# Local attention scores kept token by token: shifted by VectorE, one exponential, transposed, values summed over 64 keys per 32 tokens

**Profiler page.** The page is one execution under the profiler, slowest core; times in us unless marked ns, Lnnn a source line. Parts: engine busy times, 40 slices in busy tenths (PEclk is TensorE's granted clock), DMA queues, the critical chain, the costliest instruction groups (busy, mean ns, idle before and its releaser), DMA issues. The chain is left out here.

```text
span 1595.4 us, 41859 instructions
## 1 busy us (share of the span) xinstructions
PE 1504.4 (94%) x14000; PEld 1099.9 (69%) x14096; DVE 1159.0 (73%) x4543; ACT 973.7 (61%) x1780; POOL 935.3 (59%) x855
## 2 busy tenths in 40 slices
PE   4888849999999999999999999999999999999978
PEld 3566526777777777777777777777777777777757
DVE  5344357888888888888888888888888888888712
ACT  2666506666666666666666666666666666666641
POOL 3644445666666666666666666666666666666620
PEclk7999869999999999999999999999999999999989
DMA  6355660111111111111111111111111111111017
GB/s 189 139 173 178 231 145 29 39 42 38 38 38 38 38 41 41 39 40 38 41 41 41 41 41 41 41 41 41 41 41 41 41 41 41 55 42 42 9 60 251
DMA packets 151612, 105.10 MB, mean 66 GB/s; under 512 B 63336, under 2 KB 145688, under 8 KB 151576
## 3 DMA queue, kind: packets, MB, share of 16 engines
q1 hardware_dynamic: 150768, 104.24, 21.9%
q10 hardware_dynamic: 808, 0.42, 0.2%
HBM read 64.45 MB, written 40.16 MB: 66 GB/s over the span
## 5 line engine op out<-in xcount | busy, mean ns | idle before, releaser
L1128 POOL TENSOR_TENSOR sumxy<-xy 128x1024 f32<-128x1024 f32 x128 | 241.2, 1908 | 0.0
L1365 DVE TENSOR_REDUCE bmax<-q_bank 128x32 f32<-128x512 f32 (+3 forms) x512 | 220.4, 483 | 9.8 <-PE q_bank L1603 7.7
L1218 ACT ACTIVATE pts<-k_bank 128x512 f32<-128x512 f32 (+2 forms) x384 | 177.7, 491 | 50.1 <-PE k_bank L1639 45.6
L1462 DVE SCALAR_TENSOR_TENSOR mw<-sumxy,c,ex 128x1024 f32<-128x1024 f32 x128 | 175.5, 1391 | 3.5 <-issue 3.5
L1152 POOL TENSOR_TENSOR cw<-cw,mw 128x1024 f32<-128x1024 f32 x64 | 150.4, 2350 | 44.8 <-ACT mw L1239 42.3
L1585 PE MATMUL f_bank<-xt,wfg 128*128 128x128 f32 x1024 | 158.6, 282 | 1.8
L1585 PE MATMUL f_bank<-xt,wfu 128*128 128x128 f32 x1024 | 158.7, 277 | 0.0
L1603 PE MATMUL q_bank<-ko,qo 96*128 96x512 bf16 (+3 forms) x512 | 142.8, 306 | 11.9 <-DVE bmax L1365 10.0
L1585 PEld LDWEIGHTS f_bank<-xt,wfu 128*128 128x128 f32 x1024 | 144.5, 191 | 10.0
L1094 POOL TENSOR_TENSOR pad<-pad 128x1 f32<-128x1 f32 x32 | 6.2, 193 | 239.6 <-DVE top L1384 239.6
L1585 PEld LDWEIGHTS f_bank<-xt,wfg 128*128 128x128 f32 x1024 | 139.3, 191 | 10.3
(11 more groups left out here) (232 smaller groups left out, 3594.1 us busy)
## 6 DMA issues: line engine op xcount, KB each, us to landing
qo<-s_qs SPq DMA_DIRECT2D x192, 64.0 KB, 2.2
ko<-s_ks SPq DMA_DIRECT2D x186, 64.0 KB, 2.3
s_qs<-parts SPq DMA_DIRECT2D x8, 768.0 KB, 4.6
s_ks<-parts SPq DMA_DIRECT2D x8, 768.0 KB, 6.3
s_v<-vo SPq DMA_DIRECT2D x8, 544.0 KB, 3.0
vv<-s_v SPq DMA_DIRECT2D x32, 136.0 KB, 2.3
xin<-in_L_attn_x_dram SPq DMA_DIRECT2D x8, 512.0 KB, 9.1
s_xt<-xT SPq DMA_DIRECT2D x8, 512.0 KB, 3.1
```

The source lines that it names most:

```text
L1128: done("sum_done", g_.tensor_tensor(sumxy[:, h, :, :], xy[:, 0, h, 0:XK, None].broadcast_to([P, XK, KEYS]), xy[:, 1, h, None, :].broadcast ...
L1218: last = s.activation(pts[:, h, OFFS[j]:OFFS[j] + n], bank[:, 0:n], ACT.Exp)
L1365: last = v.tensor_reduce(bmax[:, i, h, 0:n], Q.bank(job)[:, o:o + n * BLK].rearrange("p (n j) -> p n j", j=BLK), AX.X, ALU.max)
L1462: done("mw_done", v.scalar_tensor_tensor(mw[:, h, :], sumxy[:, h, :, :].rearrange("p a b -> p (a b)"), c8[:, h, 7:8], ex[:, h % 2, :], ALU ...
```

**Starting point.**

- time, median of 3 runs: 1594.29 us (1593.24 to 1595.77)
- profiled execution: time: 1597.13 us
- profiled execution: span: 1595.4 us
- PE (matmul) busy: 1504.4 us, 94% of the span
- PEld (weight load) busy: 1099.9 us, 69%
- DVE (VectorE) busy: 1159.0 us, 73%
- ACT (ScalarE) busy: 973.7 us, 61%
- POOL (GpSimd) busy: 935.3 us, 59%
- granted TensorE clock, mean: 0.973 of full speed

**Computes.**

```python
WIN = 64
B, T, dm = x.shape          # 8, 512, 256
D = dm // H                 # 16
scale = float(np.sqrt(D))
...
wmask = (jnp.abs(pos[:, None] - pos[None, :]) <= WIN // 2) & (pos[:, None] >= pos[None, :])
logits_l = jnp.where(wmask, jnp.einsum('bhtd,bhsd->bhts', q, k) / scale, NEG)
out_l = jnp.einsum('bhts,bhsd->bhtd', jax.nn.softmax(logits_l, axis=-1), v)
gates = jax.nn.softmax(q.mean(axis=1) @ Wg + bg, axis=-1)
...
out = gates[..., 0:1] * merge(out_c) + gates[..., 1:2] * merge(out_s) + gates[..., 2:3] * merge(out_l)
return out @ Wo
```

**Change tried.** The window scores that already exist with tokens on the partitions are used for the local branch itself. VectorE takes the maxima as before and then adds their negative to the scores while it reads them out of PSUM into `wl` (`local_scores`). ScalarE takes one exponential of all of `wl`, 1024 elements per partition (`window_exp`). TensorE transposes it, two heads at a time (`local_shares`, jobs `pl0` and `pl1`, eight transposes of 128x128), ScalarE copies the result to `pT`, and `local_values` sums the values over 64 keys for each group of 32 tokens: 64 matmuls of 64 rows, 17 columns of weights and 32 moving columns. Their values come from the new tile `vw`, which holds each group's 64 keys on the partitions and is loaded by four more transfers per unit. The second score computation (`d`, `off`), its masks, `shift_l`, `shiftT`, `ptl` and `pto` are gone. The local values are now summed and transposed back during the fourth head's part of the step and normalized ahead of the next unit's local scores, instead of at the end of the step; the output tile adds the two branches in the other order.

```diff
@@ -898,12 +887,11 @@
             smax_hi = sb("smax_hi", [P, TT * HG], BF16)
             lmax = sb("lmax", [P, HG * TT])
             shift_s = sb("shift_s", [P, TT, HG, NB], BF16)
-            shift_l = sb("shift_l", [P, TT, HG, NB], BF16)
-            shiftT = sb("shiftT", [P, T], BF16)
             OFFS = [0, 512, 896, 1152]
             pts = sb("pts", [P, HG, 1280])
-            ptl = sb("ptl", [P, HG, T])
-            pto = sb("pto", [P, HG, TT - 1, 32])
+            wl = sb("wl", [P, TT, 2, 2, 64])
+            pT = sb("pT", [P, 2, T])
+            vw = sb("vw", [P, 2, T // 32, 2 * VW])
             oT = sb("oT", [P, 2, T])
             rs = sb("rs", [P, TT, HG])
             fs = sb("fs", [P, TT, HG])
...
@@ -935,10 +923,10 @@
 
 
             q_jobs = ["lc"] + [f"p{h}{k}" for h in range(HG) for k in (3, 0, 1)] + ["m0", "m1"]
-            k_jobs = ["pcT", "augco", "a0", "off"]
+            k_jobs = ["pcT", "co", "a0"]
             for h in range(HG):
-                k_jobs += [f"s{h}0", f"s{h}1", f"s{h}2"] + [f"a{h + 1}"] * (h < HG - 1) + [f"d{h}"]
-            k_jobs += ["vs", "vl", "ts", "tl"]
+                k_jobs += [f"s{h}0", f"s{h}1", f"s{h}2"] + [f"a{h + 1}"] * (h < HG - 1) + [("pl0", "pl1", "vl", "tl")[h]]
+            k_jobs += ["vs", "ts"]
 
             def ring(name, n, jobs, front=()):
...
@@ -1030,7 +1018,17 @@
                     send([(vc[:, half, :], row(s_vc, b)[g]),
                           (vv[:, half, :, :, :].rearrange("p i h d -> p i (h d)"), row(vf, b)[g]),
                           (gt[:, half, :, :].rearrange("p i n -> p (i n)"), row(s_gt, b)),
-                          (xb[:, half, :], row(tiles, b)[g])], late_in[half], N_LATE)
+                          (xb[:, half, :], row(tiles, b)[g]),
+                          *windows(b, g, half)], late_in[half], N_LATE)
+
+                def windows(b, g, half):
+
+
+                    rows = row(s_v, b).rearrange("i (q w) n -> w (i q) n", w=32)
+                    for base in range(2):
+                        cols = slice(VW * (HG * g + 2 * base), VW * (HG * g + 2 * base + 2))
+                        yield vw[64 * base:64 * base + 32, half, 1:T // 32, :], rows[:, 0:T // 32 - 1, cols]
+                        yield vw[64 * base + 32:64 * base + 64, half, :, :], rows[:, :, cols]
 
                 load_near(0, 0, 0)
                 load_parts(0, 0, 0, keys=False)
...
@@ -1164,14 +1168,14 @@
                 def branches(t):
 
                     need_before(pool, "st_at", t)
-                    K.wait_read(pool, t, "augco")
-                    K.wait_read(pool, t, "ts")
+                    K.wait_read(pool, t, "co")
+                    K.wait_read(pool, t, "tl")
                     merged = at[:, :, :, :].rearrange("p i h d -> p (i h) d")
-                    done("at_sum", g_.tensor_tensor(merged, on[:, 0, :, :, :].rearrange("p i h d -> p (i h) d"),
+                    done("at_sum", g_.tensor_tensor(merged, on[:, 1, :, :, :].rearrange("p i h d -> p (i h) d"),
                                                     co[:, :, :].rearrange("p i (h d) -> p (i h) d", h=HG), ALU.add))
                     need(pool, "at_sum", t)
-                    K.wait_read(pool, t, "tl")
-                    done("at_done", g_.tensor_tensor(merged, merged, on[:, 1, :, :, :].rearrange("p i h d -> p (i h) d"), ALU.add))
+                    K.wait_read(pool, t, "ts")
+                    done("at_done", g_.tensor_tensor(merged, merged, on[:, 0, :, :, :].rearrange("p i h d -> p (i h) d"), ALU.add))
 
                 def lead(n):
                     g_.tensor_copy(ko[SP3:P, :, :, :].rearrange("p a h t -> p (a h) t"),
...
@@ -1221,8 +1225,11 @@
                         K.released(f"s{h}{j}", last)
                     if h < HG - 1:
                         head_shifts(t, h + 1)
-                    K.wait_full(act, t, f"d{h}")
-                    K.released(f"d{h}", s.activation(ptl[:, h, :], K.bank(f"d{h}")[:, :], ACT.Exp))
+                    if h < 2:
+                        K.wait_full(act, t, f"pl{h}")
+                        K.released(f"pl{h}", s.activation(pT[:, h, :], K.bank(f"pl{h}")[:, :], ACT.Copy))
+                    elif h == 2:
+                        branch_values(t, 1)
 
                 def expert(t, h):
...
@@ -1266,11 +1273,16 @@
                     K.released("pcT", s.activation(pcT[:, :], K.bank("pcT")[:, :], ACT.Copy))
 
                 def shifts_and_blocks(t):
-                    K.wait_full(act, t, "augco")
-                    s.activation(shiftT[:, :], K.bank("augco")[:, 0:C].bitcast(BF16), ACT.Copy)
+                    K.wait_full(act, t, "co")
                     need_before(act, "at_done", t)
-                    K.released("augco", s.activation(co[:, :, :].rearrange("p i n -> p (i n)"),
-                                                     K.bank("augco")[:, C:2 * C], ACT.Copy))
+                    K.released("co", s.activation(co[:, :, :].rearrange("p i n -> p (i n)"),
+                                                  K.bank("co")[:, 0:C], ACT.Copy))
+
+                def window_exp(n):
+                    for j in range(2):
+                        Q.wait_read(act, n, f"m{j}")
+                    flat = wl[:, :, :, :, :].rearrange("p i k b w -> p (i k b w)")
+                    done("wl_exp", s.activation(flat, flat, ACT.Exp))
 
                 def head_shifts(t, h):
...
@@ -1279,9 +1291,6 @@
 
                 def openings(t):
                     head_shifts(t, 0)
-                    K.wait_full(act, t, "off")
-                    K.released("off", s.activation(pto[96:128, :, :, :].rearrange("p h i c -> p (h i c)"),
-                                                   K.bank("off")[96:128, 0:384], ACT.Exp))
                     tanh(t, "g0", hidden(0), "th_done")
 
                 def branch_values(t, k):
...
@@ -1384,11 +1394,22 @@
                             last = v.max(top[:, i, h, :], lc[:, i, h, 0:NB])
                     done("top_done", last)
 
-                def local_max(t, j):
-                    Q.wait_full(dve, t, f"m{j}")
-                    last = v.tensor_reduce(lmax[:, 8 * j:8 * j + 8], Q.bank(f"m{j}")[:, :].rearrange(
-                        "p (n k) -> p n k", k=64), AX.X, ALU.max, negate=True)
-                    Q.released(f"m{j}", last)
+                def local_scores(n, now=None):
+
+
+                    for j in range(2):
+                        Q.wait_full(dve, n, f"m{j}")
+                        last = v.tensor_reduce(lmax[:, 8 * j:8 * j + 8], Q.bank(f"m{j}")[:, :].rearrange(
+                            "p (n k) -> p n k", k=64), AX.X, ALU.max, negate=True)
+                    cn.link(last)
+                    if now:
+                        K.wait_full(dve, now, "pl1")
+                    for j in range(2):
+                        Q.released(f"m{j}", v.tensor_tensor(
+                            wl[:, :, :, j, :].rearrange("p i k w -> p k i w"),
+                            Q.bank(f"m{j}")[:, :].rearrange("p (k i w) -> p k i w", k=2, i=TT),
+                            lmax[:, 8 * j:8 * j + 8].rearrange("p (k i) -> p k i", k=2)[:, :, :, None].broadcast_to([P, 2, TT, 64]),
+                            ALU.add))
 
                 def selection(t, tiles):
                     need(dve, "strike_done", t)
...
@@ -1409,13 +1430,6 @@
                     cn.link(v.tensor_reduce(csum[:, :], pc[:, :, :, :].rearrange("p i h n -> p (i h) n"), AX.X, ALU.add))
                     done("crec_done", v.reciprocal(csum[:, :], csum[:, :]))
 
-                def local_shifts(t):
-                    for j in range(2):
-                        Q.wait_read(dve, t, f"m{j}")
-                    lm = lmax[:, :].rearrange("p (h i) -> p i h", h=HG)
-                    cn.link(v.tensor_copy(shift_l[:, :, :, 0], lm))
-                    done("shift_done", v.tensor_tensor(shift_l[:, :, :, 1], lm, shift_l[:, :, :, 0], ALU.subtract))
-
                 def selected_max(t):
                     cn.link(v.tensor_tensor(bsel[:, :, :, :], bmax[:, :, :, :], unsel[:, :, :, :], ALU.add))
                     cn.link(v.tensor_reduce(smax[:, :], bsel[:, :, :, :].rearrange("p i h n -> p (i h) n"), AX.X,
...
@@ -1553,15 +1565,14 @@
                         for part in range(3):
                             block_max(n, 3, part)
                         block_shares(n)
-                        local_max(n, 0)
-                        local_max(n, 1)
-                        local_shifts(n)
+                    normalize(t, 1)
+                    if n:
+                        local_scores(n, now=t)
                         selected_max(n)
                         pair_sums(n)
                         cn.end()
                     normalize(t, 0)
                     result(t)
-                    normalize(t, 1)
                     cf.end()
                 steps(dve, step, lead)
...
@@ -1630,26 +1641,16 @@
 
                     if part == 0:
```

(134 more changed lines are left out.)

**Estimate beforehand.** TensorE was taken to set the pace: 2.1 us net off it per unit, less 0.1 us for VectorE, is 2.0 us, times 32 units 64 us, giving about 1530 us, range 1504 to 1560.

**Effect.** The kernel now needs 3.8% less time.

The kernel after takes 1533.63 us (median of 4 runs, 1532.13 to 1534.71) against 1595.03 us: the ratio is 0.9615, 95% interval 0.9598 to 0.9631. A unit of the loop shrinks from 40.83 to 38.93 us, 1.90 us for each of 32 units. From 300 to 1450 us of both traces the granted TensorE clock was 1.00 of full speed (2.4 GHz), so the clock has no part in the gain.

The account below looks back on a forecast made before the run.

Parts of the forecast that it names:

- What bounds the kernel: Whole unit: TensorE sets the pace, its work back to back, while VectorE waits 3.2 us per unit for window scores.
- TensorE's removed work: TensorE per unit: local score jobs 2.6 us, value sums 1.2, spill-over scores 0.8, bf16 transposes 0.4 leave; 5.0 us.
- TensorE's added work: TensorE per unit: eight fp32 transposes, 1.0 us, and 64 small fp32 matmuls, shown as 128 passes, 1.9 us.
- What the other engines take back: Per unit: VectorE comes close to setting the pace itself, so 0.1 us is taken off the gain.
- VectorE's work: VectorE per unit: loses two shift_l writes, 2.3 us, gains two additions at 0.68 us; about 34 us of 39.
- The way to the slower side: TensorE's 64 small matmuls don't overlap, 40 ns per pass, 5.1 us: unit 1.1 us longer, 1630 us; slower 0.07.

**Why the prediction came out right in its sum, and what in it was wrong.**

**The cause.** The kernel went from 1595.0 to 1533.6 us by two things that need each other. First, TensorE's work per unit fell by 2.61 us: 4.93 us of second score computation, shift transposes and value sums left, 2.32 us of transposes and small matmuls came. Second, VectorE's normalization of the local values moved from the end of the unit into a wait ahead of the window maxima, so the next unit starts earlier on VectorE. With the normalization alone put back, the kernel takes 1574.5 us, so 41 of the 61 us go; some 13 of these (an estimate, 0.40 us per unit) are a new wait for a PSUM bank that only the new bank order brings, so the order is worth 28 to 41 us. With only 2.4 us of TensorE's work left out of the kernel before, it takes 1568.8 us: 28 us instead of 77. With 2.0 us per unit taken off VectorE alone, the kernel before takes 1589.6 us, 6 us less, since TensorE hardly waited for it there. And with TensorE's new pieces done twice in the kernel after, it takes 1654 us, of which about 50 us are holes that the doubling itself made (by their times, TensorE waits there for instructions that are loaded again) and about 20 us a lower clock behind them; without both it would be about 1585 us, an estimate, so the new order without the smaller work gives little. No run moves the normalization in the kernel before by itself. The parts don't add up, as the pace is set by TensorE and VectorE in turn.

**What bounds the kernel: right for the kernel before, wrong for what a saved microsecond is worth.** I had taken TensorE to set the pace, by its unbroken timeline and VectorE's wait of 3.2 us per unit. That holds before the change. (The unit was 40.83 us, not 41.4, which was 1200 us divided by 29 units; the sum doesn't use it.) It didn't follow that a microsecond off TensorE is a microsecond off the time: with 2.4 us per unit left out, TensorE waited for VectorE at three places, for block maxima, for `hT` (the hidden values of the MLP) and for `sw` (the activations of the experts), 2.0 us per unit by the weight loads, and kept 0.8 us of its gain.

**TensorE's removed work: right.** I had 5.0 us per unit, for the most part by start-to-start times; it was 4.93. The four bf16 transposes I had put at 0.4 us, their busy time; start to start they were 0.22.

**TensorE's added work: mis-sized.** I had put 128 small passes at 1.9 us by scaling the busy time of 24 passes, 0.36 us. That time holds the tail of the last matmul once. From the first start to the next line's start the 24 passes took 0.28 us, which scales to 1.5 us, and the 128 took 1.35 us, 10.5 ns each. So the net saving was 2.61, not 2.1 us per unit. The Trainium skill, page "TensorE: Matmul & The Clock Gate", section "The mechanism" of Part 3, says that a weight load overlaps running matmuls where it goes to other row groups. By that, the new matmuls, on 64 rows in turn in the upper and the lower half, would be faster than the old ones on all 128 rows; the trace agrees in direction (10.5 against 11.7 ns per pass), but no run here separates it from other causes.

**What the other engines take back: mis-sized the other way.** I had allowed 0.1 us per unit for waits; it was 0.75 in net. Of this, 0.43 us is a wait of the matmuls for VectorE's block maxima (the maxima of the selected branch's scores). With 2 us of VectorE's work ahead of them left out, the kernel after takes 1512.9 us and the unit is 0.78 us shorter; that is about the whole wait (0.86 us by the idle time of the weight loads), of which 0.26 us had been there before the change. And 0.32 us, start to start, is a wait for ScalarE's copy of the expert weights (0.25 us of it shown as idle), bared because the value sums no longer stand behind their transposes. Filling that place with other matmuls left the time at 1533.2 us: the wait only moved to the block maxima. It is luck that this error and the one above cancel (2.6 - 0.75 against 2.1 - 0.1), and so 1530 us lay close to 1533.6 us.

**VectorE's work: wrong.** I had taken the two writes of `shift_l` (the local maxima split in two bf16 parts), 2.3 us per unit, for work that leaves. They were mostly a stall. In the unit read, the write of 16 elements began at 807.41 and lasted 1.66 us, up to the end of GpSimd's pair of sums (805.24 to 809.01), and an instruction as small took 0.2 us elsewhere. With the writes left out of the kernel before, the time didn't change (ratio 0.9999), and the next large instruction, `bsel` (block maxima with the unselected blocks pushed down), went from 757 to 2007 ns. In the change the stall went to `fs` (the factors of the normalization, 207 to 869 ns), where VectorE would have waited anyway, and to `bsel` (757 to 1049 ns); VectorE's busy time rose by 27 us instead of falling by 30 (2.3 less two additions of 0.68, times 32). My 34 us of VectorE's work per unit doesn't come from these terms (by the trace it was busy for 33.3 us per unit before, and less 0.9 that is 32.4); that 34.0 us were measured is luck. The Trainium skill, page "SBUF — State Buffer", section "Who interferes with whom", says that a VectorE instruction with two inputs in SBUF contends with a GpSimd instruction that reads SBUF, over a shared port pair that is an exclusive lock. The trace agrees: `fs`, issued at 815.16 while GpSimd's product of 2.36 us ran until 816.57, ended at 816.60, and the additions of the new scores, which read one input from PSUM, took 0.685 us while GpSimd's sums ran. The first write of `shift_l`, a conversion with one input, was held as well, as its end shows.

**What I hadn't seen: the order.** The diff moves one call, VectorE's normalization of the local values, and I put it at nothing without a reason. It was worth 28 to 41 us once TensorE's work was smaller. The trace of before had the sign of it: VectorE idle for 3.2 us ahead of the window maxima, and no gap behind them up to the next unit's first product, 8.5 us, in which the normalization stood.

**The way to the slower side: not met.** I had it that the small matmuls don't overlap, at 40 ns per pass, a figure from no row. They took 10.5 ns.

**What to carry to other kernels.**

A pacing engine's saved time is kept only where the engine that feeds it is early enough: look at which wait comes next on each side of the place where work leaves, and move the feeder's deferrable work into its own idle time; here that was worth about half of the gain or more. Scale many small matmuls by start-to-start time, not by the busy time of a short burst. Before counting a VectorE instruction as work saved, see whether its end coincides with the end of a GpSimd instruction; if it does, the time can be a stall that moves to a later instruction, as here. A run that repeats unrolled work can have its instructions loaded again in the loop (164 packets here, against 19): look at the packets of the instruction queue before its time is read.

**What the runs showed of the hardware.**

- A VectorE instruction of 16 elements took 1.65 us beside a GpSimd sum of 1.9 us, and 0.2 us elsewhere. Taken out, its stall passed to the next instruction with two inputs in SBUF (0.76 to 2.0 us).
- 128 fp32 passes of 64 rows, 17 weight columns and 32 moving columns took 1.35 us. Done twice in a row, with the eight transposes doubled too, 256 passes had a hole of 2.2 us in the unit looked at. The instruction queue moved 164 packets there, against 19 in the kernel after, and each of the 39 holes of over 0.4 us ended 1.2 to 1.6 us behind the end of one.
- Behind that hole of 2.2 us the granted clock fell to its lower level (1.2 GHz): 0.59 of full speed in the mean from 825 to 828 us, and 1.00 from 828 us on. Behind a hole of 0.65 us it stayed at 1.00.
- A wait of 0.43 us per unit by the idle time of TensorE's matmuls was worth 0.78 us in the mean when it went away; the weight loads' idle time for the same wait, 0.86 us, was the better measure.
